# Next batch's preparation spread over the batch before, its scores taken by even and odd heads

**Trace summary.** One profiled execution on the slowest core, in us unless ns is written; L12 is line 12 of the kernel. 1 busy time (PEld: TensorE's weight loads), 2 busy tenths in 40 slices (PEclk: granted clock), 3 DMA queues, 4 the chain that ended last, 5 costly groups with the idle time before them and its releaser, 6 DMA issues.

```text
span 477.0 us, 9793 instructions
## 1 busy us (share of the span) xinstructions
PE 381.0 (80%) x3273; PEld 206.5 (43%) x3277; DVE 301.5 (63%) x694; ACT 187.9 (39%) x322; POOL 134.5 (28%) x106
## 2 busy tenths in 40 slices
PE   1594869786897759887978882299999999999981
PEld 1141425443564435553644442045555555555540
DVE  5487236999677797873687798735444445554450
ACT  1010423362253523443677754024444444444440
POOL 2050500020110720206020534401453434444343
PEclk9855677988899779997978995579999999999996
DMA  5959097389920495102012791638898778877754
GB/s 181 221 178 288 14 321 287 96 266 236 385 86 1 126 257 197 48 1 83 11 45 89 220 414 61 158 66 138 141 144 134 137 138 140 138 132 133 132 99 44
DMA packets 98074, 71.41 MB, mean 150 GB/s; under 512 B 71583, under 2 KB 84703, under 8 KB 98015
## 3 DMA queue, kind: packets, MB, share of 16 engines
q1 hardware_dynamic: 83046, 57.90, 45.3%
q0 software_dynamic: 7728, 11.44, 13.2%
q10 hardware_dynamic: 7260, 1.55, 2.2%
HBM read 30.26 MB, written 13.42 MB: 92 GB/s over the span
## 4 chain that ended last, share of the span: by engine, by line
PE 57%; DVE 29%; DMA 6%; issue 4%; ACT 1%; POOL 1%; POOLq 0%; ACTq 0%; DVEq 0%
PE PT L1287 11%; PE PS L1287 10%; PE PK L1197 4%; PE PY L1298 3%; PE PY L1218 3%; DVE MXW L943 3%; PE PM L1298 3%; PE PK L1202 3%; DVE MX L877 3%; PE PS L1162 3%; PE PM L1260 3%; PE PT L1162 2%; DVE PART L871 2%; DVE KS L980 2%; PE PY L1300 2%
## 5 line engine op out<-in xcount | busy, mean ns | idle before, releaser
L706 ACT ACTIVATE PR<-PK 128x384 f32<-128x384 f32 (+1 forms) x128 | 65.3, 544 | 82.0 <-PE PK L1202 81.2
L655 POOL DMA_INDIRECT out<-PR,XG x39 | 60.8, 1559 | 106.6 <-DMA out<-PR,XG 62.9
L1197 PE MATMUL PK<-CB 128*128 128x384 bf16 (+1 forms) x128 | 51.2, 400 | 9.2 <-DMA QS<-MT 7.4
L641 POOL DMA_INDIRECT xs<-XR,POS x32 | 35.2, 1100 | 59.6 <-DVE XR L1043 47.3
L1202 PE MATMUL PK<-QS,KS 99*128 99x192 bf16 (+1 forms) x256 | 50.7, 283 | 0.0
L759 ACT ACTIVATE VA<-VA 128x512 f16<-128x512 f32 x39 | 24.6, 630 | 57.9 <-DVE VA L1068 57.9
L1071 DVE TENSOR_TENSOR VA<-VA 128x512 f16<-128x512 f32 x39 | 27.0, 693 | 27.2 <-ACT VA L759 26.5
L1218 PE MATMUL PY<-PR,VA 128*32 128x192 f32 (+1 forms) x512 | 41.7, 395 | 0.7 <-ACT PR L706 0.7
L877 DVE TENSOR_REDUCE MX<-PS 128x3 f32<-128x480 f32 (+1 forms) x48 | 28.1, 599 | 18.7 <-PE PS L1162 18.4
L1202 PEld LDWEIGHTS PK<-QS,KS 99*128 99x128 bf16 x256 | 27.4, 107 | 16.6 <-issue 5.7
L877 DVE TENSOR_REDUCE MX<-PT 128x3 f32<-128x480 f32 (+1 forms) x48 | 28.1, 598 | 9.6 <-PE PT L1162 8.9
(11 more groups left out here) (205 smaller groups left out, 716.4 us busy)
## 6 DMA issues: line engine op xcount, KB each, us to landing
W1S<-w SPq DMA_DIRECT2D x27, 512.0 KB, 8.2
KS<-PART SPq DMA_DIRECT2D x24, 256.0 KB, 5.4
QS<-PART SPq DMA_DIRECT2D x18, 256.0 KB, 6.6
C<-w SPq DMA_DIRECT2D x8, 512.0 KB, 5.6
VA<-w SPq DMA_DIRECT2D x5, 512.0 KB, 9.5
X<-x SPq DMA_DIRECT2D x4, 512.0 KB, 7.4
W1S<-ctx_t SPq DMA_DIRECT2D x4, 512.0 KB, 5.2
C<-ctx_in SPq DMA_DIRECT2D x4, 512.0 KB, 8.0
```

The costliest lines, as they stand in the source:

```text
L641: pool.indirect_dma_start(xs[:, :], bass.IndirectOffsetOnAxis(POS[:, t, k:k + 1], 0), XR[:, t, k, :], None).then_inc(sent, 16)
L655: pool.indirect_dma_start(out[:, :], bass.IndirectOffsetOnAxis(XG[:, j, 0:1].bitcast(U32), 0), YO[:, j % 4, :], None, compute_op=ALU.add). ...
L706: nc.scalar.activation(PR[:, n % P_BUFS, 2 * pair:2 * pair + 2, 0:w], PK[pair][:, 0:2 * w].rearrange("p (h q) -> p h q", h=2), ACT.Exp).th ...
L1197: nc.tensor.matmul(bank_, ident_b, CB[:, C_MT + c0:C_MT + c0 + w].unsqueeze(1).to_broadcast([P, 2, w]), start=True, stop=False, skip_group ...
```

**Starting point.**

- median of 3 runs: 475.8 us (473.36 to 478.57)
- profiled execution: 478.92 us, span 477.0 us
- busy: PE / DVE / ACT / POOL: 381.0 / 301.5 / 187.9 / 134.5 us
- max pass, DVE reduce of one unit (line 877, 96 of them): 599 ns
- weight scans on DVE (line 943, 24 of them): 28.1 us

**Task.**

```python
# B, T, D = 4, 512, 256; 16 heads of 16; WINDOW = 64; 8 experts, top 2
q = layernorm(x)                       # queries
scores = q @ ctx.T / 4                 # per head; keys further than 64 away are -inf
y = softmax(scores) @ ctx              # keys and values are both ctx
x = x + tanh(g_xattn) * (y @ W_proj.T + b_proj)
h = layernorm(x)
gate = softmax(top2(h @ Wg.T))         # two experts per token
x = x + tanh(g_ffn) * sum(gate * (silu(h @ W1.T) * (h @ W2.T)) @ W3.T)
```

**Modification.**

- The next batch's max pass starts at step 0 (step 5 for the second batch) with two units a step, and uses two PSUM banks (PS) where it took turns in four (PS and PT). The two PT banks now also hold the turned tiles, and half of the projections and gates, of the first two batches.
- The first eight heads in order (groups 0 and 1) are now the even ones, the other eight the odd ones; stacks are loaded in two halves by that parity, and the even half is loaded as soon as the running batch is through with its even heads.
- Layernorm, turns and splits of the batch after the next move from steps 12 to 15 to steps 1 to 9 (third batch) or 6 to 12 (fourth). Those of the second batch stand before the first main step.
- Weight scans go from 6, 9, 9 to 8, 6, 10 per batch; the reloads behind the first eight are issued together at step 0 of the second batch.
- The work after attention takes steps 1 to 9 where it took 1 to 12. The normed rows XN2 get a tile of their own.

```diff
-SCAN_UNIT = ((10, 11, 12, 13, 14, 15), (0, 0, 1, 1, 2, 2, 3, 3, 4), (0, 0, 1, 1, 2, 2, 3, 3, 4))
+SCAN_UNIT = ((8, 9, 10, 11, 12, 13, 14, 15), (2, 4, 12, 13, 14, 15), (2, 4, 6, 7, 9, 10, 11, 12, 13, 14))
-PREPARE = {2: ["ln1"], 12: ["xn"], 13: ["kpart1", "qturn", "xbias"], 14: ["ksplit", "qpart1"], 15: ["qsplit"]}
+
+PREPARE = ({1: ["kpart1", "ln1"], 2: ["xn"], 3: ["ksplit", "qturn"], 6: ["qpart1"], 7: ["qsplit"], 8: ["xbias"], 9: ["even"]},
+           {6: ["ln1"], 7: ["xn"], 8: ["kpart1", "qturn"], 9: ["ksplit", "qpart1"], 10: ["qsplit"], 11: ["even"],
+            12: ["xbias"]})
+
+
+def heads_of(g):
+
+    first = DB * GROUP * (g % 2) + g // 2
+    return range(first, first + DB * GROUP - 1, DB)
...
-    steps = [("ln1", 0), ("xn", 0), ("qturn", 0), ("part1", 0, 0), ("split", 0, 0), ("stack", 0, 0), ("part1", 0, 1),
-             ("split", 0, 1), ("stack", 0, 1), ("vcopy", 0), ("part1", 1, 0), ("split", 1, 0), ("stack", 1, 0)]
-    steps += [("smax", 0, u) for u in range(NS * TPB)]
-    steps += [("mrow", 0), ("mturn", 0), ("ln1", 1), ("xn", 1), ("bias",)]
-
-    second = {1: [("qturn", 1)], 2: [("part1", 1, 1), ("split", 1, 1), ("stack", 1, 1), ("vcopy", 1)], 4: [("xbias", 0)],
-              6: [("xbias", 1)]}
+    steps = [("ln1", 0), ("xn", 0), ("qturn", 0), ("part1", 0, 0), ("split", 0, 0), ("part1", 0, 1), ("split", 0, 1),
+             ("stack", 0, 0), ("part1", 1, 0), ("split", 1, 0), ("vcopy", 0)]
+    smax = [("smax", 0, u) for u in range(NS * TPB)]
+    steps += smax[0:10] + [("ln1", 1)] + smax[10:]
+    steps += [("mrow", 0), ("mturn", 0), ("xn", 1), ("qturn", 1), ("part1", 1, 1), ("split", 1, 1), ("stack", 1, 0),
+              ("stack", 1, 1), ("bias",)]
+
+    second = {4: [("vcopy", 1), ("xbias", 0)], 6: [("xbias", 1)]}
...
-        first, last = (6, 13) if b == 0 else (5, 13)
+        first, last = (5, 13) if b == 0 else (0, 12)
...
-                steps += [("stack", b + 1, 0), ("stack", b + 1, 1), ("vcopy", b + 1)]
+                steps += [("stack", b + 1, 1), ("vcopy", b + 1)]
             if b + 1 < B and v == last - 1:
                 steps.append(("mrow", b + 1))
-            if b + 1 < B and v == last:
+            if b + 1 < B and v == 13:
                 steps.append(("mturn", b + 1))
-                for i in range(NCHUNKS):
-                    if SCANS[i] == (b, v):
-                        steps.append(("wscan", i))
-                        if i + E < NCHUNKS:
-                            steps.append(("wload", i + E))
+                steps += [("wscan", i) for i in range(NCHUNKS) if SCANS[i] == (b, v)]
+
+                again = [i for i in range(NCHUNKS) if SCANS[i] == (b, v) or b == 1 and v == 0 and SCANS[i][0] == 0]
+                steps += [("wload", i + E) for i in again if i + E < NCHUNKS and (b or not again)]
...
-                steps += prepare(b + 2, PREPARE.get(v, []))
+                steps += prepare(b + 2, PREPARE[b].get(v, []))
...
-    steps = [[], [("yturn", b, NG - 1), ("ynorm", b, NG - 1)], [("pturn", b, 0)], [("proj", b, 0), ("pturn", b, 1)],
-             [("proj", b, 1)], [("ln2", b)], [("xn2", b)], [("gturn", b, 0)], [("gate", b, 0)], [("gturn", b, 1)],
-             [("gate", b, 1)], [("top2", b, 0)], [("rank", b, 0), ("gates", b, 0), ("send", b, 0)]]
+    steps = [[], [("yturn", b, NG - 1), ("ynorm", b, NG - 1)], [("pturn", b, 0), ("pturn", b, 1)],
+             [("proj", b, 0), ("proj", b, 1)], [("ln2", b)], [("xn2", b)], [("gturn", b, 0), ("gturn", b, 1)],
+             [("gate", b, 0), ("gate", b, 1)], [("top2", b, 0)], [("rank", b, 0), ("gates", b, 0), ("send", b, 0)]]
+    if b == B - 2:
+        steps = [[], [("yturn", b, NG - 1), ("ynorm", b, NG - 1)], [("pturn", b, 0)], [("proj", b, 0), ("pturn", b, 1)],
+                 [("proj", b, 1)], [("ln2", b)], [("xn2", b)], [("gturn", b, 0)], [("gate", b, 0)], [("gturn", b, 1)],
+                 [("gate", b, 1)], [("top2", b, 0)], [("rank", b, 0), ("gates", b, 0), ("send", b, 0)]]
...
-        XN2 = XN[:, :, :, :, :].rearrange("p t b c h -> p t (b c h)")
+        XN2 = sb("XN2", [P, TPB, D])[:, :, :]
...
+        turns = {}
+        for b in range(B - 2):
+            turns["pturn", b, 0] = turns["proj", b, 1] = turns["gturn", b, 1] = PT[0]
+            turns["pturn", b, 1] = turns["gturn", b, 0] = turns["gate", b, 1] = PT[1]
+
         def bank_of(step):
-            return tail.get(step, PM)
+            return tail.get(step, turns.get(step, PM))
 
         def ts_of(step):
-            return tail_ts[step[2]] if step in tail else TS
+            if step[1] >= B - 2:
+                return tail_ts[step[2]]
+            return TS if step[2] == 0 else C[:, step[1] % 2, 0:2, :].rearrange("p t (b q) -> p t b q", b=DB)
...
-            return (PS + PT)[i % 4], i - 3
+            return PS[i % 2], i - 1
...
-            into, taken = (KS, QS)[side][:, b % 2, :, :], PART[:, side, part, :, :]
-            done = stack_in[side] if half != 0 else half_in
             for slot in slots:
-                if half is None:
-                    queue.dma_start(into[slot:PARTS:PARTS // HD].rearrange("p h t -> p (h t)"),
-                                    taken.rearrange("p b t -> p (b t)")).then_inc(done, 16)
-                else:
-                    queue.dma_start(into[slot:PARTS:PARTS // HD, half:H:DB, :], taken[:, half, :]).then_inc(done, 16)
+                queue.dma_start((KS, QS)[side][slot:PARTS:PARTS // HD, b % 2, half:H:DB, :],
+                                PART[:, side, part, half, :]).then_inc(stack_in[side][half], 16)
+
+        def stacks_landed(engine, b, side, half):
+
+            if side == 0:
+                engine.wait_ge(first_in, 96)
+            if side == 1 or b > 0:
+                engine.wait_ge(stack_in[side][half], 96 * (b + side))
...
+                elif step == ("stack", 0, 0):
...
                     sp.wait_ge(parts_ready[0], 1)
                     load_turned(1)
+                    load_x(1)
                     load_ctx(0)
+                    load_x(2)
...
+                    for half in range(2):
+                        for part, slots in enumerate(SLOTS_OF[0]):
+                            stack_part(sp, 1, 0, part, slots, half)
+                    load_turned(2)
...
+                    b, half = step[1:]
                     if b >= 2:
-                        sp.wait_ge(k_ready, 32 * (b - 1))
-                    for part, slots in enumerate(SLOTS_OF[side]):
-                        stack_part(sp, b, side, part, slots)
-                    if (b, side) == (1, 0):
+
+                        sp.wait_ge(k_ready, 32 * (b - 2) + 16 * (half + 1))
+                    for side in range(1 if b == 1 else 0, 2):
+                        for part, slots in enumerate(SLOTS_OF[side]):
+                            stack_part(sp, b, side, part, slots, half)
...
+                    if step[2] == 1:
+                        act.wait_ge(v_ready, step[1] + 3)
+                    nc.scalar.activation(ts_of(step)[:, :, :, :], bank_of(step)[:, :].rearrange(
+                        "p (t b q) -> p t b q", t=2, b=DB), ACT.Copy).then_inc(ts_ready, 1)
...
-                    dve.wait_ge(q_turned, 4 * min(b + 3, B))
...
-                    if b:
-                        pe.wait_ge(max_taken, NS * TPB * b)
+                    if b >= 3:
+
+                        pe.wait_ge(ts_ready, freed["gturn", b - 3, 1])
+                        pe.wait_ge(pm_free, freed["gate", b - 3, 1])
...
-                        pe.wait_ge(half_in, 96)
-                    if step[2] == 0:
-                        pe.wait_ge(stack_in[0], 96 * (b + 1))
-                    if step[2] == (0 if b else NS * TPB // 2):
-                        pe.wait_ge(stack_in[1], 96 * (b + 1))
+                    if step[2] % (NS * TPB // 2) == 0:
+                        for side in range(2):
+                            stacks_landed(pe, b, side, step[2] // (NS * TPB // 2))
...
-                        hh = GROUP * g + 2 * pair + h
+                        hh = heads_of(g)[2 * pair + h]
...
-                                                VA[:, b % 2, kt, GROUP * g + h, :],
+                                                VA[:, b % 2, kt, heads_of(g)[h], :],
...
+                        pe.wait_ge(pm_free, freed["yturn", b, NG - 1])
+                        if b + 2 < B:
+
+                            pe.wait_ge(parts_ready[1], 2 * (b + 2) + 1)
```

More of the change, by code:

```diff
@@ L157, in prepare @@
+def heads_of(g):
+    first = DB * GROUP * (g % 2) + g // 2
+    return range(first, first + DB * GROUP - 1, DB)
 def prepare(b, names):
-    made = {"kpart1": ("part1", b, 0), "ksplit": ("split", b, 0), "qpart1": ("part1", b, 1), "qsplit": ("split", b, 1)}
+    made = {"even": ("stack", b, 0), "kpart1": ("part1", b, 0), "ksplit": ("split", b, 0), "qpart1": ("part1", b, 1), "qsplit": ("split", b, 1)}
     return [made.get(name, (name, b)) for name in names]
 def schedule():
```

(109 more changed lines are left out.)

24 lines of the change are left out of this document (9 added, 15 removed).

**Forecast.** No engine fills the three main passes; VectorE's fixed order makes TensorE wait. Passes of 47, 61 and 59 us become about 42, 55 and 51: 19 us, less 3 for two-bank ties, giving 460 us, range 450 to 472.

**Effect.** New time over old: 0.9613, so faster.

| | before | after |
|---|---|---|
| median | 476.55 us (473.36 to 478.57, 4 runs) | 456.1 us (454.33 to 459.22, 4 runs) |
| profiled execution | 478.92 us, span 477.0 us | 454.33 us, span 452.0 us |

The ratio is 0.9613, 95% interval 0.9558 to 0.9669: 3.9% faster, 18 us by the ratio and 20.5 by the medians.

A forecast was written before the change was run, and what follows sets the result against it.

The forecast's parts named there:

- The cause: Main passes, 50 to 217 us: VectorE's fixed order ends the waits; TensorE waits 11.4, 8.7 and 6.3 us; hardly any work removed.
- First pass: 47 to 42 was forecast: First main pass: 47 us becomes about 42 as the stack wait and part of the norm wait go.
- The reasons given: First main pass: it loses the 4.4 us stack wait and part of its norm wait.
- Second pass: about 55: Second main pass: 61 us becomes about 55, keeping 48 us of TensorE work plus some 6 to 7 us of costs.
- 6 to 7 us: Second main pass: cost of the fourth batch's splits at steps 9 and 10 and a scan waiting for its late reload.
- Third pass: about 51: Third main pass: with no splits left it comes close to TensorE's 47.5 us, about 51 for 59.
- What follows the third pass: After 217 us: forecast only to shift.
- 3 us were taken off: Taken off the 19 us gain for the first max pass and other ties in two banks.
- the way to a slower kernel that the forecast feared: Two banks stop TensorE at nearly every long VectorE step, first max pass longer: 481 us; slower by over 1% 0.06.
- The rival, that the clock by itself made the gain: Not in the prediction; from the filling run: clock a good part of the gain, 468 to 472 us; no chance given.

The follow-up runs named there:

- undoing two parts of a schedule and leaving the third: Changed kernel with the third and fourth batch's preparation and the next batch's max pass put back late, scans and reloads left as changed: 469.81 us, ratio 0.9916.

**Why the prediction was right.**

The kernel was forecast at 460 us, within 450 to 472; it took 456.1. The cause was named rightly: nothing was removed, and the gain comes from TensorE's waits for VectorE and DMA work that stood in the wrong place of one fixed order. Two things qualify this: the granted clock of TensorE, which fell around those waits, stood nowhere in the forecast, and in the second and third pass the length came out right by misses that cancelled.

**The main cause, in two parts.** The queries of the second batch are now prepared ahead of the first main pass, and the VectorE work in the second and third pass is spread. With all of that spreading undone (layernorm and splits late, max pass from step 5, scans at the head of the passes) and the early queries kept, the kernel ran at 0.9794 of the kernel before; the whole change gives 0.9613. So the spreading is worth 0.0181 of 476.55, 8.6 us (some 4 to 13 by the two intervals), and it sits in the second and third pass: 117.4 us without it, 105.5 with it. Its parts do not add up: the max pass from step 5 alone cost 9.1 us, the scans alone 5.9. The other 9.8 us (1 less 0.9794) are the early queries and whatever else was left in: heads by parity, two banks for the max pass, turned tiles in banks of their own, the shorter work after attention. In that run's profile the first pass fell from 52.8 to 43.2 us. Putting the early queries alone back into the changed kernel cost 7.0 us (0.9760 against 0.9613; the intervals just overlap) and made the first pass 53.9 us long. But up to 4 us of that may come from a collision with GpSimd that the kernel before does not have in this pass: two split instructions took 6.1 us there instead of 1.9. The trace of the kernel before speaks for the queries as most of this second part: its first pass waited 4.4 us for their stacks, and the products of the next 9 us ran at half the clock, which cost some 4 us more (an estimate: the same product took 0.64 us there and 0.38 at the full clock). The share of the banks, of the parity and of the shorter work after attention was not measured.

**First pass: 47 to 42 was forecast, a loss of 5; it lost 9.1 (52.8 to 43.7).** The stretch of 47 us was cut at 97 us, but the pass ended at 102.6, so part of it was counted with the next. The reasons given held: the 4.4 us wait for stacks is gone, and the wait for the norm is 1.4 us instead of 3.6. What the sum left out is the granted clock, 0.81 before and 0.94 after. Both passes began at the lower of its two levels (0.50, 1.2 GHz) and rose to the full one (2.4 GHz) some 6 and 5 us in. The kernel before fell back to 0.50 within its 4.4 us wait for the stacks and stayed there for 10.2 us, and again behind the 3.6 us wait for a norm; the changed kernel stayed at the full level to the end of the pass. Stretches of the pass before, then of the pass after (length, busy time by engine, granted clock third from the end):

```profile
core 0: us, PE busy (x) PEld busy (x) DVE busy (x) ACT busy (x) POOL busy (x), PEclk, DMA share, GB/s
49.80:55.90 6.10, 6.10 (x29) 3.50 (x30) 0.83 (x6) 2.17 (x4) 5.12 (x4) 0.50 0.02 5
55.90:66.20 10.30, 6.63 (x63) 3.11 (x61) 3.89 (x6) 5.90 (x12) 1.52 (x1) 1.00 0.67 163
66.20:76.40 10.20, 9.30 (x116) 4.58 (x117) 3.62 (x6) 1.58 (x3) 0.00 (x0) 0.50 1.01 404
76.40:97.20 20.80, 17.19 (x312) 10.32 (x313) 17.52 (x35) 7.61 (x14) 1.35 (x1) 0.99 0.45 151
97.20:100.00 2.80, 2.80 (x13) 2.04 (x12) 2.80 (x4) 1.30 (x2) 1.00 (x1) 0.50 0.73 206
...
51.34:56.10 4.76, 4.76 (x23) 2.05 (x24) 4.48 (x9) 3.19 (x6) 0.00 (x0) 0.50 0.49 138
56.10:95.03 38.93, 33.40 (x524) 18.50 (x522) 34.35 (x61) 17.33 (x34) 9.01 (x5) 1.00 0.83 274
```

**Second pass: about 55, measured 56.0.** The forecast set aside 6 to 7 us for the fourth batch's splits and for a scan whose reload is late. Both are in the trace of the changed kernel: VectorE is idle 4.4 us for the reload, and TensorE waits 1.4 us some 9 us later, VectorE having had no pause since; and it waits 3.3 us for a reduce behind a split. First VectorE's line, then TensorE's:

```profile
106.55 1.22 DVE L993 TENSOR_REDUCE MXW<-W1S 128x1 f32<-128x1024 f32 x1 [4.38 <-DMA W1S<-w]
...
115.20 0.28 PE L1204 MATMUL PS<-CB 128*128 128x192 bf16 x2 [1.39 <-DVE MX L929]
...
132.12 0.18 PE L1316 MATMUL PM<-AB,CB 128*128 128x32 bf16 x1 [2.25 <-DVE YN L957]
...
138.26 0.42 PE L1204 MATMUL PS<-CB 128*128 128x96 bf16 x2 [3.31 <-DVE MX L929]
```

But these two make 4.7 of the pass's 11.3 us of idle time; 2.3 more are a wait for a norm behind the routing, which the forecast did not name. The total came out because two misses cancel: 48 us of work and 7 of waits were forecast, 44.7 (at a clock of 0.97 instead of 0.89) and 11.3 were measured. That much of the number was luck.

**Third pass: about 51, measured 49.6.** The same happened on a smaller scale: 47.5 us of work and 3.5 of waits were forecast, 44.6 and 5.0 measured. One item of its length before was missed. A split instruction took 4.55 us there instead of 1.23, while GpSimd added the bias and copied values, and a norm for which TensorE waited 4.9 us stood behind it. The new order runs them apart, and all seven such instructions take 1.23 us. What follows the third pass was forecast only to shift; it became 2.7 us shorter.

**Two banks: 3 us were taken off; the price was about that, elsewhere.** The first max pass took 22.9 us instead of 17.8, one layernorm of the second batch (2.7 us of wait) among it. But the maxima's DMA then landed after 3.6 us instead of 6.9, with the queues almost empty (DMA share 0.05 in that stretch, 0.82 before), and the first main pass began only 1.5 us later. The larger price is paid in the main passes, 9.8 us of waits for reduces, so the way to a slower kernel that the forecast feared, TensorE stopped by two banks at long VectorE steps, was real in kind; but these waits are far smaller than those they replace. No run gave the max pass four banks again, so what two of them cost in all stays open.

**The rival, that the clock by itself made the gain, got a small part.** Filling three kinds of waits of the kernel before with idle products raised the granted clock of its timed runs from 0.883 to 0.90 (middle values, same chip) and gave only 2.6 us (0.3 to 4.9); the changed kernel's runs had 0.893 and gained 18. But the clock is part of what a wait costs. Of the 23.8 us that the three passes lost between the two profiled executions, 10.9 are idle time of TensorE, 11.0 the same work at a higher clock and 1.9 work moved ahead of them. And with only the max pass put back to step 5, the second pass grew by 8.7 us, of which 7.8 were the same work at a clock of 0.82 instead of 0.97, the falls lying around three waits of 2.6 to 3.8 us. So we read the higher clock of the changed kernel as mostly a result of its shorter waits; no run held the clock fixed, and how much of the 18 us passed through it stays open.

**What to carry to other kernels.**

On an engine that goes through one fixed list, look at what stands ahead of the instruction that another engine waits for, not at the busy sum: VectorE had 21 us to spare in the first pass while splits and scans blocked norms at the head of the next two. Move such work together with the transfers it starts, and test it together: undoing two parts of a schedule and leaving the third cost 14 us here, undoing all three 8.6. And read a run's passes beside its total, and in each pass busy time beside idle time: three of the runs that put parts back met a forecast time for reasons other than those forecast with it. With the max pass or the scans alone put back, more was lost in slower products than in waits (8.6 of 12.7 and of 11.3 us over the three passes).

**What was not expected of the hardware.**

VectorE is held up by GpSimd on some operations. While GpSimd worked on 128x1024 elements, a VectorE subtraction of two SBUF tensors took 4.55 us instead of 1.23 in the kernel before:

```profile
166.19 4.55 DVE L871 TENSOR_TENSOR PART<-RES,PART 128x1024 bf16<-128x1024 f32 x1
...
166.31 2.37 POOL L621 TENSOR_TENSOR X<-X,BT 128x1024 f32<-128x1024 f32 x1
168.61 1.04 POOL L606 COPY VA<-C 128x1024 f32<-128x1024 f32 x1
```

With the second batch's queries put back into the first pass it was a cast of one SBUF tensor, 2.82 us instead of 0.69, and a subtraction, 3.24 instead of 1.23; but reading from PSUM kept its pace beside GpSimd: two subtractions with one operand in PSUM took 1.28 us together, as ever, and a reduce 0.49. GpSimd's own additions took 2.37 us as elsewhere, but for one of 2.79 beside the cast or the subtraction. The Trainium skill, GPSIMD Engine Reference, section Specifications, says that GpSimd's SBUF interfaces are shared with VectorE, with contention for instructions with two SBUF inputs or in a two-port mode. The subtractions agree with the first; whether the cast ran in such a mode no run here shows.
